# Gated ranks turned by VectorE squares and GpSimd copies in place of TensorE transposes

### Which function is being tuned?

```python
# layer 0: E = 8 experts of rank 16, top 2 of the biased logits
logits = x @ Wr.T + 5.0 * one_hot(language_id)
gates  = scatter(softmax(top2(logits)))            # 8 per token
h      = x @ A.T                                   # 8 x 16 = 128 ranks per token
x      = x + x @ W0.T + 2.0 * (h * gates) @ B
# layer 1: 5 labelers of rank 32, one per token
low    = x @ lora_A[labeler]                       # 32 ranks per token
x      = x + x @ W1.T + 0.5 * low @ lora_B.T
```

### Which lines change?

The eight TensorE transposes (four per half) are gone. In their place VectorE transposes the gated ranks of a half in one instruction, in squares of 32 x 32, into `hg_sq`; a square stays on the 32 partitions that it came from. GpSimd then copies each of the 16 squares-by-four-tiles (32 partitions x 128 elements) to the 32 partitions of its ranks, in `hgT_raw`. ScalarE and VectorE make hi and lo from `hgT_raw` in SBUF, no longer from a PSUM bank. The orders of work on TensorE, ScalarE and VectorE are changed too: `wide(0)` and `wide(1)` both stand ahead of `low_gates(0)`; VectorE splits half 0 only behind the gates of half 1.

```diff
--- before.py
+++ after.py
@@ -47,6 +49,7 @@
     RP = (RW + 63) // 64 * 64
     MP = (D + NW + 63) // 64 * 64
     HALF = N // 2
+    SQ = 32
     WARMUPS, SHORT_WARMUPS = 7, 2
     assert D == 512 and N == 512 and ER == P and E == 8 and R1 == 32 and RW - CUT <= N
 
@@ -71,6 +74,9 @@
 
         cd = sb("cd", [ER, 2, RP], F32R)
         hgT_hi, hgT_lo = sb("hgT_hi", [ER, CH, N], F32R), sb("hgT_lo", [ER, CH, N], F32R)
+
+        hg_sq = sb("hg_sq", [P, CH, ER // SQ, TPC, SQ])
+        hgT_raw = sb("hgT_raw", [ER, CH, P // SQ, TPC, SQ])
         lowT = sb("lowT", [3 * R1, CH, N], F32R)
         b1_stack = sb("b1_stack", [3 * R1, D], F32R)
         aw_raw = sb("aw_raw", [P, K, AW])
@@ -168,7 +174,8 @@
         logits_ok, top_val_ok, top_idx_ok, gap_ok = sem("logits_ok"), sem("top_val_ok"), sem("top_idx_ok"), sem("gap_ok")
         exp_ok, denom_ok, inv_ok, top_w_ok = sem("exp_ok"), sem("denom_ok"), sem("inv_ok"), sem("top_w_ok")
         gate_hot_ok, hot_w_ok, gates_ok, hg_ok = sem("gate_hot_ok"), sem("hot_w_ok"), sem("gates_ok"), sem("hg_ok")
-        hgT_done, hgT_hi_ok, hgT_lo_ok = sem("hgT_done"), sem("hgT_hi_ok"), sem("hgT_lo_ok")
+        hg_sq_ok, hgT_hi_ok, hgT_lo_ok = sem("hg_sq_ok"), sem("hgT_hi_ok"), sem("hgT_lo_ok")
+        hgT_ok = sem("hgT_ok")
 
         low_done, low_x_ok, low_g_ok, low_ok = sem("low_done"), sem("low_x_ok"), sem("low_g_ok"), sem("low_ok")
         lowT_ok, lowT_hi_ok, lowT_lo_ok = sem("lowT_ok"), sem("lowT_hi_ok"), sem("lowT_lo_ok")
@@ -183,6 +190,13 @@
 
         def blk(j):
             return slice(j * P, (j + 1) * P)
+
+
+        def by_token(t):
+            return t.rearrange("r q j t -> r j q t")
+
+        def in_order(t):
+            return t.rearrange("r (j q t) -> r j q t", j=TPC, t=SQ)
 
 
         BLOCKS = [(c, o, toks(c), bank[o]) for c in range(CH) for o in range(K)]
@@ -229,6 +243,12 @@
             pool.wait_ge(ident_set, 1)
             pool.affine_select(out=ident[:, :], in_=ident[:, :], compare_op=ALU.not_equal, fill=1.0,
                                base=0, pattern=[[-1, P]], channel_multiplier=1).then_inc(ident_set, 1)
+
+            for c in range(CH):
+                pool.wait_ge(hg_sq_ok, c + 1)
+                for q in range(P // SQ):
+                    for b in range(ER // SQ):
+                        pool.tensor_copy(hgT_raw[b * SQ:(b + 1) * SQ, c, q, :, :], hg_sq[q * SQ:(q + 1) * SQ, c, b, :, :]).then_inc(hgT_ok, 1)
 
         @block.scalar
         def _(act):
@@ -287,8 +307,8 @@
                 act.activation(top_exp[:, c * TPC:(c + 1) * TPC, 1], gap[:, c * TPC:(c + 1) * TPC], ACT.Exp).then_inc(exp_ok, 1)
 
             def hgT_half(c):
-                act.wait_ge(hgT_done, c + 1)
-                hi(hgT_hi[:, c, :], bank[4 + c], hgT_hi_ok)
+                act.wait_ge(hgT_ok, (c + 1) * (P // SQ) * (ER // SQ))
+                hi(in_order(hgT_hi[:, c, :]), by_token(hgT_raw[:, c, :, :, :]), hgT_hi_ok)
 
             def lowT_half(c):
                 act.wait_ge(lowT_ok, (c + 1) * P // R1)
@@ -305,12 +325,12 @@
             gate_exp(0)
             for t in tiles(1):
                 h_out(t)
+            gate_exp(1)
             hgT_half(0)
-            gate_exp(1)
             act.wait_ge(b1_in, 16)
             hi(b1_stack[:, :], b1_raw[:, :], b1_hi_ok)
+            hgT_half(1)
             lowT_half(0)
-            hgT_half(1)
             for n in range(0, K, 2):
                 out_copy(n)
             lowT_half(1)
@@ -421,9 +441,14 @@
                                   hb[:, s, hg_cols].rearrange("p j (e r) -> p j e r", e=E),
                                   gates[:, s, :].unsqueeze(3).to_broadcast([P, TPC, E, R0]), ALU.mult).then_inc(hg_ok, 1)
 
+            def turn_hg(c):
+                dve.wait_ge(hg_ok, c + 1)
+                dve.transpose(hg_sq[:, c, :, :, :].rearrange("p b j t -> p j b t"),
+                              hb[:, c * TPC:(c + 1) * TPC, hg_cols].rearrange("p j (b r) -> p j b r", r=SQ)).then_inc(hg_sq_ok, 1)
+
             def hgT_half(c):
                 dve.wait_ge(hgT_hi_ok, c + 1)
-                lo(hgT_lo[:, c, :], bank[4 + c], hgT_hi[:, c, :], hgT_lo_ok)
+                lo(in_order(hgT_lo[:, c, :]), by_token(hgT_raw[:, c, :, :, :]), in_order(hgT_hi[:, c, :]), hgT_lo_ok)
 
             def pick_x(c):
                 s = slice(c * TPC, (c + 1) * TPC)
@@ -463,10 +488,12 @@
 
             top_two(0)
             gate(0)
+            turn_hg(0)
             pick_x(0)
-            hgT_half(0)
             top_two(1)
             gate(1)
+            hgT_half(0)
+            turn_hg(1)
             pick_x(1)
             dve.wait_ge(b1_hi_ok, 1)
             lo(b1_stack[R1:2 * R1, :], b1_raw[R1:2 * R1, :], b1_stack[R1:2 * R1, :], b1_lo_ok)
@@ -511,12 +538,6 @@
                     mm(h_bank(t)[:, 0:NW], x_hi[:, k, s], mn_lo[:, k, narrow_cols])
                     last = mm(h_bank(t)[:, 0:NW], x_lo[:, k, s], mn_hi[:, k, narrow_cols], stop=(k == K - 1))
                 last.then_inc(h_done, 1)
-
-            def transpose_hg(c):
-                pe.wait_ge(hg_ok, c + 1)
-                for i, t in enumerate(tiles(c)):
-                    last = nc.tensor.transpose(bank[4 + c][:, blk(i)], hb[:, t, hg_cols], ident[:, :])
-                last.then_inc(hgT_done, 1)
 
             def low_gates(c):
                 pe.wait_ge(hgT_hi_ok, c + 1)
@@ -622,21 +643,16 @@
             for t in range(TILES):
                 narrow(t)
 
-            pe.wait_ge(ident_set, 2)
+            wide(0)
+            wide(1)
             pe.wait_ge(cd_hi_ok, 2)
             pe.wait_ge(cd_lo_ok, 2)
-            transpose_hg(0)
-            wide(0)
             pe.wait_ge(hb_ok, TILES)
             low_gates(0)
             experts_out(0)
-            wide(1)
             experts_out(1)
             wide(2)
             experts_out(2)
-
-            pe.wait_ge(low_g_ok, TPC)
-            transpose_hg(1)
             wide(3)
             experts_out(3)
             pe.wait_ge(b1_hi_ok, 1)
@@ -645,6 +661,8 @@
             pe.wait_ge(lowT_lo_ok, 1)
             for n in range(K):
                 labelers_out(n)
+
+            pe.wait_ge(low_g_ok, TPC)
             low_gates(1)
             pe.wait_ge(out_ok[0], 1)
             wide(K)
```

### Where does the old version spend its time?

How to read it: one execution, slowest core, us unless ns; L and a number is a source line. 1 busy time by engine, 2 the same in 40 slices (tenths; PEclk the granted TensorE clock), 3 DMA queues, 4 the chain that set the end, 5 groups by cost and what they waited for, 6 DMA issues and landing times.

```text
span 72.0 us, 1057 instructions
## 1 busy us (share of the span) xinstructions
PE 68.2 (95%) x393; PEld 60.9 (85%) x393; DVE 42.8 (59%) x114; ACT 27.3 (38%) x66; POOL 0.8 (1%) x8
## 2 busy tenths in 40 slices
PE   5999999999979999999999999999999999999950
PEld 2379999999779999999998988888888888889940
DVE  0086582799999960079406999995549995103200
ACT  5362780899996222243332400006450006006020
POOL 4000000000000000000000000000000000000000
PEclk9999999999999999999999999999999999999999
DMA  0989699999100000000000000000007800000942
GB/s 5 299 296 347 197 338 311 357 366 376 43 1 0 0 0 0 0 0 18 0 0 0 0 0 0 0 0 0 0 0 270 310 13 0 0 0 0 362 148 73
DMA packets 3717, 7.43 MB, mean 103 GB/s; under 512 B 544, under 2 KB 800, under 8 KB 3712
## 3 DMA queue, kind: packets, MB, share of 16 engines
q1 hardware_dynamic: 3712, 7.37, 29.3%
HBM read 5.27 MB, written 2.10 MB: 102 GB/s over the span
## 4 chain that ended last, share of the span: by engine, by line
PE 68%; DMA 16%; DVE 8%; ACT 2%; issue 1%; SPq 1%
PE ps L486 67%; DMA lr_raw<-in_lr 16%; DVE x_lo L323 3%; DVE mn_lo L323 2%; PE ps L518 1%; ACT r_hi L236 1%; DVE l_lo L323 1%; DVE b_lo L323 1%; DVE lr_raw L329 1%; SPq L201 1%; ACT xy L301 1%; SPq L200 1%; DVE r_lo L323 0%
## 5 line engine op out<-in xcount | busy, mean ns | idle before, releaser
L486 PE MATMUL ps<-x_hi,mn_hi 128*128 128x512 f32 (+1 forms) x36 | 13.4, 372 | 0.0
L486 PE MATMUL ps<-x_hi,mn_lo 128*128 128x512 f32 (+1 forms) x36 | 13.2, 366 | 0.0
L486 PE MATMUL ps<-x_lo,mn_hi 128*128 128x512 f32 (+1 forms) x36 | 13.2, 365 | 0.0
L486 PE MATMUL ps<-mn_lo,x_hi 128*128 128x296 f32 x32 | 9.5, 298 | 0.0
L486 PE MATMUL ps<-mn_hi,x_lo 128*128 128x296 f32 x32 | 9.5, 298 | 0.0
L486 PE MATMUL ps<-mn_hi,x_hi 128*128 128x296 f32 x32 | 9.5, 298 | 0.0
L236 ACT ACTIVATE lowT<-lowT_raw 32x512 fp32r<-32x512 f32 x4 | 2.5, 631 | 14.9 <-DVE lowT_raw L453 14.8
L486 PE MATMUL ps<-r_hi,l_hi 128*128 128x288 f32 (+1 forms) x32 | 7.8, 337 | 0.0
L486 PEld LDWEIGHTS ps<-x_hi,mn_lo 128*128 128x128 f32 x36 | 6.8, 188 | 1.1
L486 PEld LDWEIGHTS ps<-x_lo,mn_hi 128*128 128x128 f32 x36 | 6.8, 189 | 1.0
L486 PEld LDWEIGHTS ps<-x_hi,mn_hi 128*128 128x128 f32 x36 | 6.8, 188 | 1.0
(11 more groups left out here) (75 smaller groups left out, 108.2 us busy)
## 6 DMA issues: line engine op xcount, KB each, us to landing
xy<-in_x SPq DMA_DIRECT2D x8, 256.0 KB, 5.6
out<-xy SPq DMA_DIRECT2D x7, 256.0 KB, 2.3
lr_raw<-in_lr SPq DMA_DIRECT2D x3, 592.0 KB, 5.3
lr_raw<-in_lr0r SPq DMA_DIRECT2D x1, 320.0 KB, 3.2
lr_raw<-in_lr0f SPq DMA_DIRECT2D x1, 272.0 KB, 2.7
aw_raw<-in_aw SPq DMA_DIRECT2D x1, 272.0 KB, 5.7
b_raw<-in_b SPq DMA_DIRECT2D x1, 256.0 KB, 6.1
out<-xy SPq DMA_DIRECT2D x2, 128.0 KB, 1.7
```

The costliest lines, as they stand in the source:

```text
L486: return nc.tensor.matmul(to, stationary, moving, start=start, stop=stop)
```

### What were the times without the change?

| what | value |
|---|---|
| time, median of 3 runs | 73.02 us (72.91 to 73.14) |
| profiled execution: its own time / its span | 73.79 us / 72.0 us |
| PE busy | 68.2 us (95%) |
| PEld (weight loads, overlapped) busy | 60.9 us (85%) |
| DVE busy | 42.8 us (59%) |
| ACT busy | 27.3 us (38%) |
| POOL busy | 0.8 us (1%) |
| granted TensorE clock | 1.0 of full speed |

### Faster or slower?

The edit cost 1.1% of the run time.

| | before | after |
|---|---|---|
| median | 72.98 us (72.91 to 73.14, 6 runs) | 73.84 us (73.61 to 74.41, 6 runs) |
| median on another chip, side by side | 73.36 us (72.83 to 74.33, 19 runs) | 73.98 us (73.46 to 74.56, 10 runs) |

The ratio after to before is 1.0109 (95% interval 1.0079 to 1.0139) on the first chip and 1.0092 (1.0032 to 1.0153) on the second: the change makes the kernel about 1% slower. The profiled execution after took 73.61 us with a span of 71.8 us.

What follows compares the result with a forecast made beforehand. The prediction took TensorE to bound the kernel from 35 us on: 73.02 - 0.88 = 72.1 us if it never waits. With a wait of some 0.4 us at lowT it gave 72.6 us, range 72.0 to 75.0 us.

Steps and rivals of the forecast that it cites:

- TensorE's first wait: At the low gates of half 0: gated ranks ready at 42.0 us, TensorE wants them at 42.5 us, so no wait.
- the wait for the labelers' low ranks: At the labelers of half 0: lowT ready near 51.6 us or later, TensorE there at about 51.8; wait some 0.4 us.
- The gain of the removed transposes: On TensorE's chain of matmuls: two groups of transposes, 0.44 us each, come off, 0.88 us in all.
- 1 us lost to VectorE: In GpSimd's sixteen copies of half 0: about 1 us lost to VectorE's simultaneous work, moving their end from 39.7 to 40.7 us.
- the slack that the forecast had counted: At the low gates of half 0: ranks ready half a microsecond before TensorE wants them, 42.0 against 42.5 us.
- a few tenths each: At lowT of half 0: half 1's sixteen copies may hold back VectorE's two-input passes by a few tenths each.
- case for the other side: Slower copies or mutual holding: half 0's ranks 1 us late, TensorE waits about 2 us more, 74.9 us; slower 0.38.
- the main case: Whole kernel: no wait at the low gates, some 0.4 us at lowT, about half the gain lost, 72.6 us; faster 0.50.

### Why was the prediction wrong?

The forecast was 72.6 us, faster; the kernel takes 73.84 us, about 1% more than before. That time lies in the range given, but the sign was wrong. Two steps failed: the loss at TensorE's first wait, put at nothing and measured at 0.60 us, and the wait for the labelers' low ranks, put at 0.4 us by another cause and measured, with the restarts around it, at 0.8 us.

**The main cause.** The 16 copies per half, by which GpSimd moves the squares that VectorE has transposed, are held by VectorE's passes that read two tensors from SBUF, and this turns a change that would win 0.9 us into one that loses 0.6 us. Sixteen copies take 6.46 us in half 0 and 7.38 us in half 1; with VectorE's long passes made to read one tensor for the same time, they take 5.50 and 5.51 us, TensorE no longer waits for the gated ranks or for the labelers' low ranks, and the kernel took 72.20 us where the kernel before took 73.58 us. TensorE's waits that follow from the holds are the whole loss: from the last narrow matmul to the end there are 35.12 us before, 35.71 us after, and 34.18 us with the holds gone, the same as with the copies left out altogether (34.19 us). So the waits and the restarts behind them cost 35.71 - 34.19 = 1.52 us against the 0.93 us that the removed transposes give.

**The gain of the removed transposes: right.** It was put at 0.88 us, from two groups of 0.44 us in the chain of matmuls. With GpSimd's copies left out, the time from the last narrow matmul to the end shrank by 0.93 us.

**The first wait, at the low gates of half 0: the step failed.** The copies were put at 292 ns each, 4.7 us for sixteen, plus 1 us lost to VectorE, and so 0.5 us ahead of TensorE. The duration was right (290 ns), by luck in part, as it was that of another operation on 128 partitions. The loss was right too (0.96 us), but it had been put in without any working from VectorE's passes. What was left out is the 0.06 us between two copies; sixteen take 5.5 us unhindered, so 6.46 us with the holds in place of 5.7. That is 0.8 us, more than the slack that the forecast had counted; VectorE's turn, the first copy's start and the two splits took 0.2 us more than forecast between them. Without the holds the ranks would still have come in time. TensorE then began the matmuls that read the gated ranks (the low gates) 6.21 us behind the last narrow matmul instead of 5.61 us: a loss of 0.6 us where none was forecast.

**The second wait, at the labelers: foreseen in its place, wrong in its cause and size.** The labelers' low ranks (lowT) of half 0 must be ready when TensorE comes to the last matmuls of the half. The forecast had a wait of 0.4 us, from a VectorE chain that starts later and is held back by the copies. Its own figures gave no wait without that holding back (lowT at 51.6 us, TensorE at 51.8 us), so the 0.4 us stood on "a few tenths each" that no row showed. The trace shows the hold in the other direction: VectorE's long passes of half 1 kept their 0.8 us and the copies waited, for 1.87 us in all, so that sixteen took 7.38 us. The way from there to TensorE goes through ScalarE, which stood waiting for the last copy (50.2 us) while lowT had been turned at 48.52 + 1.30 = 49.8 us, and then split the gated ranks for 0.6 us first. With ScalarE's two splits swapped, TensorE's wait there was gone (9.33 us from the low gates to the labelers instead of 10.04 us) and the kernel took 73.34 us, beside 73.58 us for the kernel before. The prediction had this order of ScalarE only in its case for the other side. At its 5.7 us a series the copies of half 1, begun near 43.0 us, would have ended near 48.7 us and ScalarE would have been free for lowT; the missing gaps and the larger hold put them behind it.

**The case for the other side: the right mechanism, too large.** It was named as 0.4 us a copy, or GpSimd and VectorE holding each other up for their whole instructions. Both came close to what happened: the copies averaged 0.40 and 0.46 us in the two halves, and six of the 32 were held to the end of a VectorE pass (VectorE itself lost little). It was priced at 74.9 us and measured 73.84 us: TensorE's two waits came to 0.6 and 0.7 us where the case had the ranks of half 0 about 1 us late and about 2 us more at the labelers (72.1 + 1 + 2 is 75.1 us, so its sum is not exact either), and half 1's copies ended at 50.2 us (51.0 us if counted from the last narrow matmul as it stood in the trace that the forecast read), not behind 52. It had stood behind the main case, at 0.38 for slower against 0.50 for faster, though VectorE's work that would run beside the copies, six long two-input passes, was in the trace of the kernel before.

**The hold itself.** In the changed kernel a copy that starts 0.14 us behind such a pass of VectorE (the pick of the labelers' x part, half 1) ends 0.16 us behind the pass's end (0.80 us instead of 0.29 us); four VectorE passes with one input in PSUM leave the copies at 0.29 us; and with reductions in place of the two-input passes all 32 copies lie between 282 and 294 ns. The Trainium skill, page "SBUF — State Buffer", section "Who interferes with whom", states that a VectorE instruction with two SBUF inputs contends with a GpSimd instruction that reads SBUF, that the port pair which they share is an exclusive lock and the order of issue decides who blocks, and that a `tensor_reduce` never contends on trn2. The three readings above agree with it.

**The new orders of work: rightly left out of the sum.** With TensorE's transposes kept and only the orders changed the kernel took 73.39 us beside 73.58 us.

### What carries over to other kernels?

Before work is moved to GpSimd, lay its window over VectorE's timeline and mark the passes that read two tensors from SBUF: each can hold one copy to its own end, and in a series of copies that sit on the way to TensorE these holds add up (here 0.96 and 1.87 us on 5.5 us). Price a series of short GpSimd instructions by the distance from start to start, not by the duration of one. And when a result comes late on an in-order engine, look at what stands ahead of it in that engine's order: one swap on ScalarE took away a 0.7 us wait for lowT, which does not depend on the copies at all.

### What did the runs show of the hardware that was not expected?

- A GpSimd copy of 32 partitions by 128 float32 elements, to the same or to other partitions, took 290 ns with 0.06 us between two, so 16 took 5.50 us; which of the four blocks of 32 partitions it reads and writes made no difference (282 to 294 ns over all 32).
- Where a copy was under way first, VectorE's pass was the longer one: with the long two-input passes beside the copies replaced, the gates' product over 512 elements started 0.27 us before the last copy of half 0 ended and took 0.82 us, against 0.69 us with GpSimd idle, and that copy was not held. That VectorE waited for the copy fits this, but no run tests it.
- One hold moved another: making the pick of the labelers' x part read one tensor took a hold of 0.5 us away and shortened half 0's copies by 0.96 us, since the series then ended ahead of the gates' product.
